# Embedding kernel: tables 24 and 25 read column by column from SBUF instead of a gather and 0/1 products

### Which function is being tuned?

```python
h = relu(dense @ W0 + b0); h = relu(h @ W1 + b1)
b_mlp_out = h @ W2 + b2                                     # (2048, 128)
emb = vmap(lambda tbl, idx: tbl[idx])(emb_tables, emb_indices)
T = concatenate([b_mlp_out[:, None, :], transpose(emb, (1, 0, 2))], axis=1)
Z = einsum('bnd,bmd->bnm', T, T)
row, col = triu_indices(27, k=1)
return concatenate([b_mlp_out, Z[:, row, col]], axis=1) @ Wp + bp   # (2048, 512)
```

### What does the change do?

Table 24 leaves GpSimd's list. Tables 24 and 25 are loaded to a staging area, turned by TensorE and copied to SBUF as `columns` (128 numbers on partitions, 6250 columns). For each example ScalarE copies one column of table 24, and VectorE one column of table 25, straight to `vecT`. The column numbers are 16-bit, two in a word of `column_idx`; each engine loads 16 words to registers, splits each in two, and issues 32 copies with the column as a register offset. The 0/1 products are gone. The indices of the row DMAs and of the columns are turned on TensorE instead of being loaded again. The diff, cut to its core:

```diff
-    PICKED = TABLES - 1
-    BY_ROW = PICKED - 2
+    BY_ACT, BY_DVE = TABLES - 2, TABLES - 1
+    GATHERED = TABLES - 2
+    BY_ROW = GATHERED - 2
+    CHUNK = 32
+    STEPS_ACT = ((1, 3), (0, 2))
+    STEPS_DVE = ((0, 2, 4), (0, 1, 3))
...
+        columns = [sb(f"columns{h}", [P, VOCAB]) for h in range(len(HELD))]
+        stage = sb("stage", [CUT, CUTS, D])
...
         def _(sp):
...
+            for k in range(CUT_LOADS):
+                load(0, k)
+            for k in range(CUT_LOADS):
+                sp.wait_ge(stage_turned, min(TURNS, -(-(k + 1) * LOADED // GROUP)))
+                load(1, k)
...
         def _(pool):
-                for n in [n for k in range(GROUPS) for n in pool_tables(s, k)]:
+                for n in [n for k in range(GROUPS) for n in (group_tables(k) if t < SLOTS else pool_tables(s, k))]:
...
         def _(pe):
-            hot_rows(0, 0, AHEAD * SET)
...
+            for h in range(len(HELD)):
+                for c in range(CUTS):
...
+                    mm = pe.transpose(turn_banks[g % TURN_BANKS][:, place * CUT:(place + 1) * CUT], stage[:, c, :],
+                                      ident[0:CUT, 0:CUT])
...
+            pe.wait_ge(columns_dve, DVE_TURNS)
+            pe.wait_ge(columns_act, ACT_TURNS)
...
-                            if k < SETS - AHEAD:
-                                hot_rows(i, (AHEAD + k) * SET, (AHEAD + k + 1) * SET)
-                        else:
-                            hot_rows(i + 1, BESIDE * (k + 1), min(BESIDE * (k + 2), AHEAD * SET - 2))
...
-                    pe.wait_ge(hot_copied, SLOTS * (i + 1))
+                    pe.wait_ge(picked_act, SLOTS * i + s + 1)
+                    pe.wait_ge(picked_dve, SLOTS * i + s + 1)
...
         def _(act):
...
+            for g in [g for g in range(ALL_TURNS) if not turned_by_dve(g)]:
+                act.wait_ge(stage_turned, g + 1)
+                h, c = g // TURNS, GROUP * (g % TURNS)
+                m = min(GROUP, CUTS - c)
+                act.activation(column_parts[h][:, c:c + m, :],
+                               turn_banks[g % TURN_BANKS][:, 0:m * CUT].rearrange("d (c p) -> d c p", p=CUT),
+                               ACT.Copy).then_inc(columns_act, 1)
...
+            def load_picks(i, s, chunk):
+                words = slice(chunk * CHUNK // PER_WORD, (chunk + 1) * CHUNK // PER_WORD)
+                _, pairs_of = nc.values_load_multi_w_load_instructions(
+                    column_idx[HELD.index(BY_ACT)][:, bass.ds(i, 1), s, words].rearrange("a b w -> a (b w)"),
+                    engines=[mybir.EngineType.Activation], min_val=0, max_val=(VOCAB - 1) * ((1 << 16) + 1),
+                    skip_runtime_bounds_check_because="two indices, each clamped to the table's rows by VectorE")
+                return [within(pick) for word in pairs_of for pick in (word % (1 << 16), word >> 16)]
+
+            def pick(s, first, picks):
+                for p, column in enumerate(picks):
+                    made = act.activation(vecT[s][:, first + p, 1 + BY_ACT:2 + BY_ACT],
+                                          columns[HELD.index(BY_ACT)][:, bass.ds(column, 1)], ACT.Copy)
+                return made
+
+            def tile(i, s, first):
+                chunk = 2
+                for k in range(GROUPS):
...
+                    if k in STEPS_ACT[s]:
+                        made = pick(s, chunk * CHUNK, load_picks(i, s, chunk))
+                        chunk += 1
+                        if chunk == PICKS and not first:
+                            made.then_inc(picked_act, 1)
...
+                after = (i, 1) if s == 0 else (i + 1, 0)
+                pick(after[1], 0, load_picks(*after, 0))
+                act.wait_ge(turned, SLOTS * i + s + 2)
...
+                picks = load_picks(*after, 1)
+                pick(after[1], CHUNK, picks[0:CHUNK // 2])
+                act.wait_ge(projected, SLOTS * i + s + 1)
...
+                pick(after[1], CHUNK + CHUNK // 2, picks[CHUNK // 2:CHUNK])
...
         def _(dve):
...
-            def hot_set(i, q):
-                if type(i) is not int or q >= RING:
-                    dve.wait_ge(hot_used, SETS * i + q - RING + 1)
-                for k in range(SET):
-                    made = dve.tensor_scalar(hot[0:CUT, (q % RING) * SET + k, :],
-                                             hot_row[0:CUT, bass.ds(i, 1), :, :].rearrange("q i s p -> q (i s p)"),
-                                             cut_row[0:CUT, q * SET + k:q * SET + k + 1], None, ALU.is_equal)
...
+            def pick(s, first, picks):
+                for p, column in enumerate(picks):
+                    made = dve.tensor_scalar(vecT[s][:, first + p, 1 + BY_DVE:2 + BY_DVE],
+                                             columns[HELD.index(BY_DVE)][:, bass.ds(column, 1)], one[:, :], None, ALU.mult)
+                return made
+
+            def tile(i, s, first):
+                chunk = 1
+                for k in range(GROUPS):
...
+                    if k in STEPS_DVE[s] and not first:
+                        made = pick(s, chunk * CHUNK, load_picks(i, s, chunk))
+                        chunk += 1
+                        if chunk == PICKS:
+                            made.then_inc(picked_dve, 1)
+                after = (i, 1) if s == 0 else (i + 1, 0)
+                picks = load_picks(*after, 0)
+                pick(after[1], 0, picks[0:CHUNK // 2])
+                dve.wait_ge(gram_done, SLOTS * i + s + 1)
...
+                pick(after[1], CHUNK // 2, picks[CHUNK // 2:CHUNK])
```

More of the change, by code:

```diff
@@ L50, in recommender_kernel @@
     ROW_BYTES = 4 * D
-    PICKED = TABLES - 1
-    BY_ROW = PICKED - 2
-    PIECES = [(0, 2), (2, 13), (13, PICKED)]
+    BY_ACT, BY_DVE = TABLES - 2, TABLES - 1
+    GATHERED = TABLES - 2
+    BY_ROW = GATHERED - 2
+    LOCAL = TABLES - BY_ROW
+    PIECES = [(0, 2), (2, 13), (13, TABLES)]
+    PER_WORD = 2
+    CHUNK = 32
+    PICKS = P // CHUNK
+    STEPS_ACT = ((1, 3), (0, 2))
+    STEPS_DVE = ((0, 2, 4), (0, 1, 3))
+    assert PICKS == 4
     CUT = 125
     CUTS = VOCAB // CUT
[L56 to L61, removed]
+    assert CUT * CUTS == VOCAB
     CUT_LOADS = 5
     LOADED = CUTS // CUT_LOADS
+    TURNS = -(-CUTS // GROUP)
+    HELD = (BY_DVE, BY_ACT)
+    ALL_TURNS = TURNS * len(HELD)
+    TURN_BANKS = 4
+    DVE_TURNS = (TURNS + 1) // 2
+    ACT_TURNS = ALL_TURNS - DVE_TURNS
+    ACT_FIRST = TURNS // 2
     EVEN = CUT // 16 * 16
@@ L73, in group_tables, with group_of, first_of @@
     def group_tables(k):
-        return range(k * GROUP, min(PICKED, (k + 1) * GROUP))
+        return range(k * GROUP, min(GATHERED - 1, (k + 1) * GROUP)) if k < GROUPS - 1 else range(GATHERED - 1, GATHERED)
+    def group_of(n):
+        return n // GROUP if n < GATHERED - 1 else GROUPS - 1
+    def first_of(k):
+        return group_tables(k)[0]
     def pool_tables(s, k):
@@ L93, in recommender_kernel @@
         ident = sb("ident", [P, P])
[L94 to L102, removed]
-        near_start = sb("near_start", [1, STEPS, P], i32)
[L104 to L110, removed]
+        raw_idx = sb("raw_idx", [P, TABLES, TILES], i32)
+        clamped = sb("clamped", [P, TABLES, TILES])
+        table_i = sb("table_i", [P, GATHERED], i32)
+        table = sb("table", [P, GATHERED])
+        table_plus = sb("table_plus", [P, GATHERED, TILES])
+        row_idx = sb("row_idx", [P, GATHERED, TILES], i32)
+        below = sb("below", [P, LOCAL, TILES])
+        local = sb("local", [P, LOCAL, TILES])
+        one = sb("one", [P, 1])
+        near_start = sb("near_start", [1, STEPS, P], i32)
+        column_idx = [sb(f"column_idx{h}", [1, STEPS + 1, SLOTS, P // PER_WORD], i32) for h in range(len(HELD))]
+        columns = [sb(f"columns{h}", [P, VOCAB]) for h in range(len(HELD))]
+        column_parts = [columns[h][:, :].rearrange("d (p c) -> d c p", c=CUTS) for h in range(len(HELD))]
         dense_sb = sb("dense_sb", [P, TILES, FEATURES])
@@ L122, in recommender_kernel @@
         wp_pair = sb("wp_pair", [PAIRS + 1, CHUNKS, OUT])
-        rows = [sb(f"rows{s}", [P, PICKED, D]) for s in range(SLOTS)]
+        rows = [sb(f"rows{s}", [P, GATHERED, D]) for s in range(SLOTS)]
         vecT = [sb(f"vecT{s}", [P, P, N]) for s in range(SLOTS)]
+        stage = sb("stage", [CUT, CUTS, D])
         prod = sb("prod", [P, N + HALF, Q])
@@ L135, in recommender_kernel @@
         mlp_ps = ps("mlp_ps", [P, 512])
-        hot_ps = ps("hot_ps", [P, 512])
-        dense_ps = [mlp_ps, hot_ps]
+        spare_ps = ps("spare_ps", [P, 512])
+        dense_ps = [mlp_ps, spare_ps]
+        flat_ps = [trans_ps[k][:, :, :].rearrange("p a b -> p (a b)") for k in range(2)]
+        near_ps = [gram_ps[:, h, :] for h in range(2)]
+        turn_banks = [flat_ps[0], flat_ps[1], pair_ps[:, :], out_ps[:, :]]
         idx_loaded = [sem(f"idx_loaded{k}") for k in range(len(PIECES))]
@@ L153, in recommender_kernel @@
         idx_ready = sem("idx_ready")
[L154 to L164, removed]
```

(194 more changed lines are left out.)

136 lines of the change are left out of this document (51 added, 85 removed).

### What did one profiled run look like?

One profiled execution on the slowest core, in us unless ns is written; L12 is line 12 of the kernel. 1 busy time (PEld: TensorE's weight loads), 2 busy tenths in 40 slices (PEclk: granted clock), 3 DMA queues, 4 the chain that ended last, 5 costly groups with the idle time before them and its releaser, 6 DMA issues.

```text
span 510.6 us, 16008 instructions
## 1 busy us (share of the span) xinstructions
PE 439.0 (86%) x5778; PEld 327.1 (64%) x5778; DVE 234.7 (46%) x587; ACT 123.2 (24%) x230; POOL 374.0 (73%) x400
## 2 busy tenths in 40 slices
PE   4579793798989999998989896998789987799966
PEld 2467672477766767686757775686566856567644
DVE  6976252353444526353545343453525525354234
ACT  3002230123322313223312331223213222123221
POOL 6777777777777777777777777777777777777760
PEclk9799997999999999999999999999989999999989
DMA  9984333343434343433334343333433334343330
GB/s 209 247 160 63 53 78 53 56 75 54 75 52 74 54 64 65 73 53 54 73 54 74 54 75 52 75 54 52 74 57 72 54 53 73 54 74 54 74 52 21
DMA packets 23325, 36.83 MB, mean 72 GB/s; under 512 B 11824, under 2 KB 13744, under 8 KB 23183
## 3 DMA queue, kind: packets, MB, share of 16 engines
q0 software_dynamic: 12544, 25.72, 33.7%
q1 hardware_dynamic: 5492, 4.84, 4.2%
q10 hardware_dynamic: 5276, 6.13, 3.8%
HBM read 32.45 MB, written 4.19 MB: 72 GB/s over the span
## 4 chain that ended last, share of the span: by engine, by line
POOL 73%; issue 23%; PE 2%; DMA 1%; POOLq 0%; ACT 0%; DVE 0%; DVEq 0%
POOL rows L256 73%; DMA rows<-in_L_rec_emb_tables_dram,row_idx 1%; PE out_ps L355 1%; PE gram_ps L337 0%; DMA raw_idx<-in_r_emb_indices_dram 0%; PE hot_ps L282 0%; POOLq L80 0%; PE out_ps L342 0%; PE trans_ps L325 0%; ACT out_sb L453 0%; ACT vecT L425 0%; PE pair_ps L350 0%; PE gram_ps L350 0%; DVE row_idx L481 0%; DVE table_plus L477 0%
## 5 line engine op out<-in xcount | busy, mean ns | idle before, releaser
L256 POOL DMA_INDIRECT rows<-in_L_rec_emb_tables_dram,row_idx x392 | 373.1, 952 | 121.3 <-issue 119.2
L282 PE MATMUL hot_ps<-hot,hot_table 125*128 125x256 f32 x850 | 216.6, 394 | 9.1 <-DVE hot L510 9.0
L282 PEld LDWEIGHTS hot_ps<-hot,hot_table 125*128 125x128 f32 x850 | 158.0, 196 | 49.0 <-issue 27.1
L510 DVE TENSOR_SCALAR hot<-hot_row,cut_row 125x256 f32 (+1 forms) x435 | 134.3, 374 | 28.0 <-PE hot_ps L282 27.1
L543 DVE COPY vecT<-trans_ps 128x512 f32<-128x512 f32 (+1 forms) x56 | 59.5, 1062 | 132.8 <-PE trans_ps L325 132.8
L425 ACT ACTIVATE vecT<-trans_ps 128x512 f32<-128x512 f32 (+1 forms) x56 | 60.5, 1079 | 127.5 <-PE trans_ps L325 127.5
L325 PE MATMUL trans_ps<-ident,rows 128*128 128x128 f32 x400 | 64.2, 278 | 23.1 <-DMA rows<-in_L_rec_emb_tables_dram,row_idx 15.4
L337 PE MATMUL gram_ps<-vecT 128*27 128x27 f32 x4096 | 59.5, 194 | 24.0 <-ACT vecT L412 7.6
L325 PEld LDWEIGHTS trans_ps<-ident,rows 128*128 128x128 f32 x400 | 50.2, 142 | 37.8 <-issue 18.4
L337 PEld LDWEIGHTS gram_ps<-vecT 128*27 128x27 f32 x4096 | 48.4, 104 | 38.8 <-issue 21.5
L559 DVE STREAM_TRANSPOSE prod<-gram_ps 128x864 f32<-128x864 f32 x16 | 17.3, 1083 | 74.3 <-PE gram_ps L337 74.3
(11 more groups left out here) (46 smaller groups left out, 113.4 us busy)
## 6 DMA issues: line engine op xcount, KB each, us to landing
rows<-in_L_rec_emb_tables_dram SPq DMA_DIRECT2D x1024, 0.5 KB
rows<-in_L_rec_emb_tables_dram,row_idx POOLq DMA_INDIRECT x392, 2.5
out_dram<-out_sb ACTq DMA_DIRECT2D x16, 256.0 KB, 3.1
hot_table<-in_L_rec_emb_tables_dram SPq DMA_DIRECT2D x5, 560.0 KB
hot_raw<-in_r_emb_indices_dram ACTq DMA_DIRECT2D x1, 1024.0 KB, 9.0
w_sb<-in_L_rec_W_dram ACTq DMA_DIRECT2D x1, 512.0 KB
wp_pair<-in_L_rec_Wp_dram SPq DMA_DIRECT2D x14, 26.0 KB
hot_table<-in_L_rec_emb_tables_dram SPq DMA_DIRECT2D x5, 65.0 KB
```

The lines of the kernel that those rows point to most:

```text
L256: pool.indirect_dma_start(out=rows[s][:, n, :], out_offset=None, in_=table_rows, in_offset=bass.IndirectOffsetOnAxis(ap=row_idx[:, n, t:t ...
L282: mm = pe.matmul(hot_ps[:, 0:SLOTS * P], hot_table[:, c, :], hot[0:CUT, c % (RING * SET), :], start=(c == 0), stop=(c == CUTS - 1))
L510: made = dve.tensor_scalar(hot[0:CUT, (q % RING) * SET + k, :], hot_row[0:CUT, bass.ds(i, 1), :, :].rearrange("q i s p -> q (i s p)"), cut ...
```

### What were the times without the change?

| | before |
|---|---|
| time, median of 3 runs (lowest to highest) | 513.0 us (512.6 to 514.66) |
| the profiled execution's own time / its span in the trace | 512.45 us / 510.6 us |
| TensorE matmul, busy | 439.0 us (86%) |
| GpSimd, busy | 374.0 us (73%) |
| VectorE, busy | 234.7 us (46%) |
| ScalarE, busy | 123.2 us (24%) |
| mean granted TensorE clock | 0.977 |

### What did the forecast say?

It took ScalarE's work per tile, above the 29.5 us of gathers, to bound the kernel: 40 us start + 16 x 30.5 us = 528 us, with some 10 us for register loads and tail 537 us, range 497 to 585.

### Did it help?

Run time went up by 27.4%.

| | before | after |
|---|---|---|
| time, median of 4 runs (lowest to highest) | 513.63 us (512.6 to 514.66) | 653.72 us (650.63 to 658.09) |
| ratio, 95% interval | | 1.274 (1.271 to 1.278) |
| the profiled execution's own time / its span | 512.45 / 510.6 us | 658.09 / 656.3 us |
| TensorE matmul, busy | 439.0 us (86%) | 360.4 us (55%) |
| GpSimd, busy | 374.0 us (73%) | 356.7 us (54%) |

The kernel became 27% slower, about 140 us. These lines are the page of the changed kernel: what the DMA moved, the chain of waits by engine and by line, and the groups of the gathers and of the column copies (busy, mean ns | idle before, what ended it).

What follows compares the result with a forecast made beforehand.

Steps and rivals of the forecast that it cites:

- what GpSimd would give: GpSimd's gathers: 377 left, 15 fewer at 1.256 us each, worth 18.8 us.
- slower: Whole kernel: slower than before, chance 0.72, since ScalarE's 30 to 31 us a tile exceeds 29.5 us of gathers.
- the faster kernel of 494 us: ScalarE's single-column copies follow in under 0.16 us, GpSimd still sets the end, 513.0 - 18.8 = 494 us; faster: chance 0.22.
- a tile at 30.5 us as ScalarE's own work: ScalarE in each of 16 tiles: 24 to 25 us of column copies plus about 6 of old work, 30 to 31 us.
- some 10 us: Register loads and the tail: added once to the 528 us of start and tiles, giving 537 us.
- having room: TensorE, relieved of 850 matmuls, was said to have room; VectorE's single columns were expected to be cheaper than ScalarE's.
- a ScalarE copy: ScalarE's single-column copies: about 0.19 to 0.20 us each, by the slope from 0.31 us (117 elements) and 0.36 us (169).
- VectorE's single columns should be cheaper: VectorE's 128 column copies a tile for table 25: cheaper than ScalarE's, no size given.
- The late start: Start of the kernel: two tables, 6.4 MB, must arrive and be turned, so the first tile starts at about 40 us.

### Why was the prediction right in direction and wrong in mechanism and size?

**Main cause.** The kernel became slower because each of the 2 x 128 column copies a tile takes its column from a register, and a register instruction of its own stands in front of it. With all copies kept but their columns fixed, so without loads and register instructions, the kernel took 523.9 us; with the loads and one register instruction for 32 copies 540.4; with one for each copy, which is the change, 653.7. Without any column copies it took 492.3 us, 21 us less than before. So of the 161 us that the column copies cost, about 113 came with the register instructions, 16 with the loads and 32 with the copies themselves, and 140 us are left as the loss.

**Right: what GpSimd would give.** 15 gathers fewer at 1.256 us were put at 18.8 us and the end at 494 us, if nothing else stood in the way. With the column copies left out the kernel took 492.3 us beside 514.1, and GpSimd was 72% of the chain again.

**Right in direction, in part by luck: "slower".** The prediction said so because ScalarE's own work, 30 to 31 us a tile, would not fit beside the 29.5 us of gathers. It does fit, with some 27 us (128 copies at 0.140 us, about 3 of loads and 6 of old work, an estimate). The copies followed each other at 0.140 us, under the 0.16 us below which the prediction itself gave the faster kernel of 494 us. The kernel was slower for another reason, the next step.

**The step that failed: a tile at 30.5 us as ScalarE's own work, with "some 10 us" for register loads and the tail.** The prediction took a tile's time to be that of its fullest engine, put no time on waits for TensorE, and let VectorE and TensorE pass as having room. A tile took 37.8 us. From ScalarE's first column copy at 49.9 us, 16 tiles at 37.8 us end at 655 us, about the measured 653.7. ScalarE's 128 copies, its loads and its old work are some 27 us a tile, yet the kernel with ScalarE's copies alone took 604.7 us, and in it TensorE waited 97.2 us for ScalarE's group copies. Each lump of 32 copies, 4.5 to 5.4 us, stands in an in-order queue in front of the copy that frees TensorE's next bank, and TensorE's wait then delays the other engine and GpSimd, which waited 123.5 us for TensorE. What counts is the round through TensorE and both copying engines, not the fullest of them.

The register work lengthens this round. It was taken for loads that a copy mostly hides, and the register instruction in front of each copy had no term at all. The loads were indeed small alone: 16.5 us, as a load of 1.1 us runs beside a group copy of about the same length. The register instructions are 95 ns on VectorE and 76 ns on ScalarE and stretch a copy from 0.123 to 0.170 us and from 0.095 to 0.140 us. That is 128 x 0.047 = 6.0 us a tile on VectorE and 5.8 us on ScalarE, or 96 and 92 us in 16 tiles. With fixed columns, so without this work, a tile took 29.7 us, the pace of the gathers. A term for it would still not have mended the sum, because a copy with its register instruction was cheaper on ScalarE than the 0.19 to 0.20 us that the prediction gave a copy without one.

**Wrong for a reason of size: a ScalarE copy.** It was put at 0.19 to 0.20 us, drawn out to one element from two copies of 117 and 169 elements. With fixed columns the copies followed each other at 0.095 us, with registers at 0.140. The two copies had other access patterns and lay far from one element; a line through them has no end to trust. By the Trainium skill (VectorE: DVE Perf Modes, section on the TRN2 errata) a ScalarE copy from SBUF takes 224 cycles and one for each element at 1.2 GHz, so an estimate of 187 ns here; the trace has that as the length of a record (median 188 ns with fixed columns), but not as the distance of one copy from the next, which is half of it.

**Wrong: "VectorE's single columns should be cheaper".** They were dearer, 0.170 against 0.140 us, and alone they cost as much as ScalarE's: 607.0 us with VectorE's copies only, 604.7 us with ScalarE's only. By the prediction's own measure VectorE was the engine that did not fit: its copies (21.8 us a tile), other work (about 5), idle time in front of copies (3.0) and at the loop's turns (1.4) make some 31 us against 29.5, an estimate from the changed kernel's rows.

**The late start was larger than forecast.** ScalarE's first column copy began at 49.9 us, not 40.

**Not the cause by themselves: the clock, the tables.** The granted clock fell from 0.977 to 0.710. The kernel without column copies, which also lacks the 850 matmuls and turns both tables, ran at 0.784 and took 492.3 us. With the matmuls put back the clock was 0.862 and the time 693.9 us. What the slower clock adds inside the longer chain was not measured alone.

**Open: how the 113 us divide.** The register instructions slow each copy, but they also lengthen the code. In the changed kernel VectorE stood idle 3.4 to 4.1 us at each of six turns of the loop, 22.2 us in all, without waiting for any engine; with loads but without those instructions it stood there for 0.7 to 1.5 us and until TensorE released it. So at most some 20 us of the 113 lie there, an estimate, if all of it was on the path. ScalarE's idle time at a turn does not come from the register instructions: it was 2.5 to 3.3 us in the changed kernel and still 2.2 to 3.2 us with fixed columns. The Trainium skill (Runtime: NRT & Kernel Launch, Instruction fetch mechanics) says that a taken branch out of the fetched window has to wait for code by DMA; the trace agrees in so far as the instruction queue moved 1.04 MB, against 0.06 before, 0.63 with fixed columns and 0.67 and 0.68 with one engine's copies alone, but no run held the code's length fixed. Nor did a run part the register instruction from the register address that the copy then uses.

### What carries over to other kernels?

Before work is cut into hundreds of small instructions with register addresses, count what each needs in its engine's queue, the register instruction included, and multiply by their number: 0.045 us times 128, some 6 us a tile, was more here than the 1.2 us a tile that the gathers saved. And don't test the sum against each engine alone: small copies that stand in order in front of a copy for which TensorE waits lengthened the whole round here, though ScalarE by itself had time left.

### What did the runs show of the hardware?

- A copy of one column of 128 x 1 follows the next at 0.095 us on ScalarE and 0.123 us on VectorE, though each record is about 0.19 to 0.20 us long: records overlap, and their mean length is not the pace.
- A register instruction in front of it (95 ns on VectorE, 76 ns on ScalarE) is hidden by about half: it adds 0.047 and 0.045 us.
- A load of 16 index words from SBUF to registers takes 1.10 us on VectorE's queue and 1.02 us on ScalarE's, and runs while a long instruction in front of it still executes.
- At a turn of the loop VectorE idled 3.4 to 4.1 us in the changed kernel (561 instructions a turn in its queue), and 0.7 to 1.5 us, ended by TensorE, with fixed columns or with loads alone (289 and 313). ScalarE idled 2.5 to 3.3 us with 582 instructions, 2.2 to 3.2 with 310 and 1.9 to 2.9 with 334. Before, with 94 and 57 instructions a turn, neither engine showed such idle time.
